# Other row buffers for the first expert batches, and another order in the tail of the mixing stage

**Trace summary.** How to read it: one execution, slowest core, us unless ns; L and a number is a source line. 1 busy time by engine, 2 the same in 40 slices (tenths; PEclk the granted TensorE clock), 3 DMA queues, 4 the chain that set the end, 5 groups by cost and what they waited for, 6 DMA issues and landing times. The chain is left out here.

```text
span 1911.3 us, 35511 instructions
## 1 busy us (share of the span) xinstructions
PE 1579.4 (83%) x9290; PEld 1194.0 (62%) x9290; DVE 1077.5 (56%) x3471; ACT 859.5 (45%) x2040; POOL 1040.8 (54%) x1023
## 2 busy tenths in 40 slices
PE   7988996889768999998898988441379999999982
PEld 3466664656446777676676666321379988888871
DVE  4122334777721244676858567776345577777764
ACT  3421222323124556775675857641145544555541
POOL 6040003677774333335766767667776666666652
PEclk9999997999888999999999999765689999999996
DMA  8936554996448586767785655597466688888884
GB/s 300 277 81 184 144 131 147 344 366 259 155 161 315 200 304 246 255 219 250 275 303 198 217 175 184 189 402 263 162 195 202 189 279 290 290 274 280 283 266 169
DMA packets 246482, 450.23 MB, mean 236 GB/s; under 512 B 92976, under 2 KB 175072, under 8 KB 243680
## 3 DMA queue, kind: packets, MB, share of 16 engines
q1 hardware_dynamic: 170736, 243.03, 40.0%
q0 software_dynamic: 47856, 147.81, 20.9%
q10 hardware_dynamic: 27712, 57.28, 9.1%
HBM read 282.46 MB, written 241.80 MB: 274 GB/s over the span
## 5 line engine op out<-in xcount | busy, mean ns | idle before, releaser
L918 POOL DMA_INDIRECT y_b<-h_y,h_ix x314 | 315.9, 1006 | 165.7 <-issue 114.7
L918 POOL DMA_INDIRECT y_a<-h_y,h_ix x208 | 210.0, 1010 | 229.6 <-ACT h_y L1574 187.9
L884 POOL DMA_INDIRECT xs_b<-h_x,slot_of x256 | 257.9, 1007 | 117.8 <-issue 77.2
L1251 PE MATMUL ps<-w_all,h_pair 128*128 x832 | 288.1, 470 | 0.0
L1169 PE MATMUL ps<-w_all,h_xT 128*128 x1280 | 264.5, 329 | 0.2
L884 POOL DMA_INDIRECT xs_a<-h_x,slot_of x192 | 192.9, 1005 | 114.2 <-issue 57.6
L1261 PE MATMUL ps<-w_all,h_pair 89*128 (+1 forms) x832 | 222.8, 390 | 29.4 <-ACT h_y L1574 29.4
L1261 PEld LDWEIGHTS ps<-w_all,h_pair 89*128 89x128 f32 (+1 forms) x832 | 159.9, 195 | 95.5 <-issue 46.4
L1518 ACT COPY h_xT<-ps 128x256 f32<-128x256 f32 x320 | 119.1, 372 | 212.6 <-PE ps L1162 212.6
L1169 PEld LDWEIGHTS ps<-w_all,h_xT 128*128 128x128 f32 x1280 | 201.4, 191 | 3.1 <-issue 2.6
L1186 PE MATMUL ps<-w_all,h_hT 96*128 x640 | 194.7, 385 | 4.0 <-issue 1.6
(11 more groups left out here) (280 smaller groups left out, 2758.5 us busy)
## 6 DMA issues: line engine op xcount, KB each, us to landing
xs_b<-void_d SPq DMA_DIRECT2D x40, 1128.0 KB, 8.2
h_x<-xs_b SPq DMA_DIRECT2D x80, 564.0 KB, 5.5
h_c<-y_a ACTq DMA_DIRECT2D x28, 768.0 KB
xs_a<-void_d ACTq DMA_DIRECT2D x16, 1128.0 KB, 14.2
w_all<-in_exp SPq DMA_DIRECT2D x6, 2560.0 KB, 22.0
h_e<-xs_a SPq DMA_DIRECT2D x26, 564.0 KB, 4.8
h_x<-xs_a SPq DMA_DIRECT2D x26, 564.0 KB, 4.7
h_x<-y_b SPq DMA_DIRECT2D x28, 512.0 KB
```

The source lines that it names most:

```text
L884: pool.indirect_dma_start(xs_d[L.name], bass.IndirectOffsetOnAxis(ap=slot_of[:, g * GT + j, k:k + 1], axis=0), h_x[:, g % q["slots"], j, : ...
L918: pool.indirect_dma_start(y_d[L.name], bass.IndirectOffsetOnAxis(ap=h_l[L.name]["ix"][:, i % IX:i % IX + 1], axis=0), result_buffer(L, i), ...
L1251: m = pe.matmul(out_, h_pair[:, i % 2, c * P:(c + 1) * P], w_all0[:, bass.ds(e * L0.W + c * 2 * L0.H, 2 * L0.H)], start=False, stop=(c == ...
```

**Old kernel.**

- time, median of 3 runs: 1914.76 us (1909.45 to 1922.37)
- profiled execution: 1913.07 us, span 1911.3 us, granted clock 0.926
- PE busy: 1579.4 us (83%)
- POOL busy: 1040.8 us (54%)
- DVE busy: 1077.5 us (56%)
- ACT busy: 859.5 us (45%)

**Computes.**

```python
x = x + tanh(g_xattn[0]) * xattn(layernorm(x), ctx, ctx, ...)   # 16 heads
x = x + tanh(g_ffn[0]) * L0_ffn(layernorm(x), ...)              # 16 experts, 6 per token, + a shared one
x = x + tanh(g_xattn[1]) * wkv(w, u, layernorm(x), ctx)         # recurrence along 64 steps
x = x + tanh(g_ffn[1]) * L1_ffn(layernorm(x), ...)              # 64 experts, 8 per token
```

```python
probs = softmax(xf @ gate_w.T)
_, idx = top_k(probs + gate_b, 6)
weights = take_along_axis(probs, idx, axis=1)
```

**Patch.** In the first mixture, batches 0 to 3 use the two `h_e` buffers in turn (2 and 3 wait until 0 and 1 are consumed), batch 4 uses `h_x[2]`, batch 5 `h_x[3]`, and from there on the four go round. In VectorE's mixing steps, group 6's weights and slots are worked in two early steps in place of four later ones; the addition of the last group's choices comes behind the row pieces of its step; and what stood behind the last step (how many groups each batch needs, tile counts for groups 0 to 6) is done inside the last group's steps.

```diff
+        def first_slot(m):
+            return m if m < 2 else (m - 2) % len(x_ring["a"])
+
         def batch_buffer(L, m):
+            if L is L0:
+                return x_ring["a"][first_slot(m)]
             first, ring = x_first[L.name], x_ring[L.name]
...
+            if L is L0:
+                return lay["a"]["x_in"][first_slot(m)], sum(first_slot(i) == first_slot(m) for i in range(m))
...
+                def consumed(m):
+                    sp.wait_ge(q["t_done"], HB * (m + 1) + (0 if L is L0 else 2))
+                    sp.wait_ge(q["ix_ready"], m + 1)
...
                     elif L is L0:
-                        sp.wait_ge(row_st[m], 16 * GT * L0.K * (NG // NB))
+                        sp.wait_ge(row_st[m - 2], 16 * GT * L0.K * (NG // NB))
...
                 def batch_in(m):
-                    if m >= nb:
-                        sp.wait_ge(q["t_done"], HB * (m - len(x_ring[L.name]) + 1) + (0 if L is L0 else 2))
-                        sp.wait_ge(q["ix_ready"], m - len(x_ring[L.name]) + 1)
+                    if L is L0 and m in (2, 3):
+                        consumed(m - 2)
+                    elif m >= (nb + 2 if L is L0 else nb):
+                        consumed(m - len(x_ring[L.name]))
                     else:
                         dispatched_from(m)
...
+            late_pieces = (16, 19, 21, 22)
+
             def mixing(j):
                 if j == 30:
                     prepared()
+                if (NG - 2, 14) in rows_at(j):
+                    second_weights(NG - 2)
+                if (NG - 2, 15) in rows_at(j):
+                    slots_of(L1, NG - 2)
...
-                if j == KEYS0 + GROUP_STEPS * (NG - 1) - 1:
-                    last_choices_added()
...
                 for g, p in rows_at(j):
+                    if g == NG - 2 and p in late_pieces:
+                        continue
...
+                    if g == NG - 1 and p == 5:
+                        groups_needed(L1)
+                        for i in range(NG - 1):
+                            tiles_after(L1, i)
+                if j == KEYS0 + GROUP_STEPS * (NG - 1) - 1:
+                    last_choices_added()
 
             first_experts()
-            groups_needed(L1)
-            for g in range(NG):
-                tiles_after(L1, g)
+            tiles_after(L1, NG - 1)
             tiles_counted(L1)
```

More of the change, by code:

```diff
@@ L1228, in tr @@
                 def tr(j):
-                    nb = len(x_ring["a"])
+                    rows = batch_buffer(L0, j // HB)
                     if j % HB == 0:
-                        pe.wait_ge(q["x_in"][j // HB % nb], 16 * (j // HB // nb) + 16)
+                        landed, n = batch_landed(L0, j // HB)
+                        pe.wait_ge(landed, 16 * n + 16)
                     for c in range(KC):
                         m = pe.transpose(ps[:, j % 2, c * P:(c + 1) * P],
-                                         x_ring["a"][j // HB % nb][:, j % HB, c * P:(c + 1) * P], ident[:])
+                                         rows[:, j % HB, c * P:(c + 1) * P], ident[:])
                     m.then_inc(q["t_done"], 1)
```

**Predicted.** The prediction took the mixing stage to be bound by TensorE's waits for rows at its start and GpSimd's waits for slots at its end: 1914.8 - 21 - 7, about 1887 us, range 1878 to 1907.

**After the run.** The kernel now needs 1.0% less time.

The changed kernel takes 1896.25 us (median of 4 runs, 1890.05 to 1898.86) where the kernel before took 1916.32 us beside it: a ratio of 0.9895, 95% interval 0.9870 to 0.9921, so 15 to 25 us less.

A forecast was written before the change was run, and what follows sets the result against it.

The forecast's parts named there:

- the start of the mixing stage: First mixture's start: TensorE runs on without its two waits for rows; gain about 21 us.
- The old waits at the start go: Mixing stage's start: TensorE's 6.59 and 15.62 us waits go, as the third and fourth batch use buffers freed early.
- open question: Mixing stage's start: whether the fourth batch needs more than six groups was not shown; the 21 us assumed it does not.
- What ends the lead: Mixing stage's start: TensorE reaches the sixth batch near 578 us; its rows, behind the last group, come at about 580.
- the case that the fifth batch needed the rows of the seventh group: Mixing stage's start: if only the fifth batch needs the seventh group, the time is about 1897 us.
- other cases: Mixing stage's start: if the fourth batch needs a seventh group, only the tail's 7 us stay, about 1907 us.
- The tail: Mixing stage's end: GpSimd's 4.45 and 2.97 us waits for slots go, so its last sends end about 7 us earlier.
- The counts taken off the stage's end: Mixing stage's end: the tile counts moved away lie in TensorE's wait and bring nothing more.
- The strongest way to a slower time: Fourth batch needs the last group and VectorE finishes that group's slots after GpSimd is free: about 1918 us; slower by over 1% 0.03.

**Why the prediction was right in its direction and too large in its sum.**

The prediction was 1887 us, 28 us less: 21 us from the start of the mixing stage and 7 us from its tail. Measured were 1896.25 us, 20 us less. Both mechanisms were there; both terms were too large, the first by more, because new rows were not the only thing TensorE needed: it ran into a wait of 8.86 us for a free result slot and kept 15.6 us of a 27.7 us lead.

**The old waits at the start go (right).** TensorE had stood 6.59 and 15.62 us because the third and fourth batch of rows were loaded into buffers from which the last groups were still being sent. With two free buffers used twice both waits are gone, and at tile 19 (counted from 0) TensorE is 27.7 us ahead. That is more than the 22.2 us of waiting, because the tile behind each wait had been slow too: 5.30 and 5.59 us in place of 2.64, at a mean granted clock of 0.58 and 0.50. The prediction did not name this part. Its open question, whether the fourth batch needs the rows of the seventh group, is answered by that batch's issue at 543.47 us: the seventh group is reported only behind the sends of the last, the last of which starts at 573.57 us.

**What ends the lead (wrong).** The prediction let TensorE run on to the batch that waits for the last group's rows, near 580 us, took that landing for the only limit, and priced the start at 21 us (its own figures, 602.6 for that batch before and 580.2 after, make 22.4; before, the batch began at 604.55). It left out the other end of the pipe. The results go into 13 slots, each free again when GpSimd's scatter of its content has landed, and GpSimd scatters no result before its last row is sent, here not before 576.99 us. In the changed kernel ScalarE stood 10.53 us before the 14th result, until 584.35 us, for the store issued then; TensorE stood 8.86 us and then worked its next tile at a lowered clock, in 4.76 us in place of 2.64. Of the 27.7 us, 15.6 were left. That this is the cause, and not the end of the dispatch as such, is shown from both sides. With 13 more slots the wait was gone, TensorE waited 1.14 us for the rows, and 24.3 us of lead were left (counted from the stage's first transposes, where the changed kernel had 14.6). In that profile the last group's rows also came 2.9 us earlier, counted in the same way; less that, some 21 us would have been left with slots enough, an estimate from these two figures, and what was forecast. With 8 slots in place of 13 the wait began five tiles earlier, 3.8 us were left and the kernel took 1907.29 us. In the kernel before the change, 8 slots cost nothing (ratio 0.9999, 0.9979 to 1.0019): the old waits for rows had held TensorE back for longer than the slots would have. The limit was there all along, and the change ran into it.

The prediction also named 1897 us, for the case that the fifth batch needed the rows of the seventh group. The time came out there, but not for that reason: the fifth batch was loaded at 549.64 us, before the seventh group was reported, and its rows were there in time. So it is in part luck that the time lies in the stated range, whose slow end stood for other cases.

The landing is not to be read from the row of the scatter itself. That row is 0.96 us long, while the profile gives 3.4, 6.1 and 7.5 us as least, median and most from issue to landing of these stores. The Trainium skill says it on the page "Perfetto Trace Analysis", section "DMA Instruction — SWDGE (GPSIMD)": the end of such a row is the end of descriptor generation, not of the movement. The trace agrees: the row ends at 577.95, the slot comes free near 584.3.

**The tail (right, a little too large).** GpSimd had waited 4.45 us for the slots of group 5 and 2.97 us for those of group 6. Both waits are gone, and the last send, which the second mixture's fourth batch waits for, comes 5.3 us earlier behind the last tile (192.5 in place of 197.8 us). With VectorE's order changed alone the stretch was 192.6 us and the kernel 4 to 10 us faster. The two waits make 7.4 us, less the usual gap of 0.30 us each 6.8; the forecast took the sends as equally fast. The 64 sends of groups 5 and 6 now take 84.6 us (1243.58 to 1328.17), before 83.3 (1263.05 to 1349.03, less 2.67 of waiting). Six of them now last 1.23 to 1.41 us in place of 0.97, before three (1.18 to 1.46). This does not go with a busy DMA: five of the six fall between 1278 and 1291 us, when the DMA moved only 78 to 140 GB/s, while at 400 GB/s, from 1243 to 1278 us, no send took more than 1.13 us. Eight of the nine lie beside operations of VectorE on 128 x 512 elements, the ninth beside one on 128 x 320; that these slow them is not shown.

**The counts taken off the stage's end (right).** They were forecast to bring nothing, as the second mixture waits for the last send in any case. Put back, they made its wait 26.75 us in place of 31.20, and the time stayed (1895.17 us).

**The strongest way to a slower time (did not come).** That needed the slots of the last group, 7, to come late. They were ready in time: GpSimd goes from group 6 to group 7 (at 1328.17 us) with its usual gap of 0.30 us.

So the outcome is this: the row buffers took 22.2 us of waiting for rows away, and with it some 6 us of slow tiles, and uncovered a wait for result slots, for a net 15 to 17 us at tile 25 (14.6, 16.9 and 17.0 in three profiles with this start), and the new order in the tail added 5.3 us. What stays open is the sum of the parts: measured alone they make 28 us by the ratios, together 20, with an uncertainty of 3 to 5 us on each.

**What to carry to other kernels.**

When a change takes a wait from the head of a pipeline, follow the work to the pipe's other end before pricing it: count the output slots, and look for the first time at which any of them can come free again. Here one line of arithmetic would have done it, 13 slots, a tile every 2.64 us, and a first store that the trace of before already showed at 576.73 us. And a wait that fills a stretch hides every shorter limit under it; a limit that costs nothing in the old trace (here 8 slots as good as 13) may be the next one to bind.

**What was not expected of the hardware.**

- A scattered store of 128 rows of 1 KB took 2.4 to 8.7 us from issue to landing in the 60 us behind the dispatch, with medians of 5.9 to 7.0 us in six profiles, though the engine's own row lasts 0.97 us.
- A wait on TensorE cost more than itself. Waits of 6.59 and 15.62 us in the kernel before were followed by tiles of 5.30 and 5.59 us in place of 2.64, at a mean granted clock of 0.58 and 0.50; one of 8.86 us by a tile of 4.76 us. A wait of 1.14 us left the clock at 1.00.
- Single scatters of GpSimd took up to 1.46 us in place of 0.97 beside VectorE's operations on 128 x 512 elements, while in a stretch with the DMA at 400 GB/s none took more than 1.13.
